# Scores and value products of the sorted pairs in row tiles of 64, each run of 128 small products in two halves

## The diff under test

The sorted pairs no longer use zero padding. Their queries are kept plain (`q_plain`, a view of the same tile) and their turned probabilities in `pts`. The scores of a bucket are now two products, one for each head, each over the head's 64 partitions with 32 stationary columns (queries) and 64 moving ones (keys); the two heads' scores go to two banks, which become full together, after the second half. The value products take each bucket by itself: two row tiles of 64 partitions, 64 stationary columns, 32 moving ones, again into two banks. So each kind has 64 products a pair where it had 32, and these come in two halves of 32 products, with steps of other work between them. ScalarE evicts a bank of queries and one of probabilities in one instruction each instead of two, and the value products in two banks of 512 columns instead of four of 256, all after the second half; VectorE's lower parts likewise. The output product waits for both banks. The memset of `ptz` is gone, and the order of the steps around these is changed as the first hunk shows.

```diff
--- before.py
+++ after.py
@@ -109,25 +109,26 @@
                   ("pv", prev, 0), ("pt", prev, 3), ("pv", prev, 1)]
         elif p % 2 == 0:
             s += [m[0][0], m[1][0], m[0][1], ("kv", p, 0, 0), m[0][2], m[0][3], m[1][1], ("kv", p, 0, 1), m[1][2], m[1][3],
-                  ("kv", p, 1, 0), ("kv", p, 1, 1), ("q", p, 0), ("pt", prev, 0), *mix[0], ("pt", prev, 1), ("pv", prev, 0), ("pv", prev, 1), *mix[1]]
+                  ("kv", p, 1, 0), ("kv", p, 1, 1), ("q", p, 0), ("pt", prev, 0), *mix[0], ("pt", prev, 1), *mix[1]]
 
         if p % 2 == 0:
-            s += [("sorted", p, 0), ("pv", prev, 2), *mix[2], ("sorted", p, 1), ("pv", prev, 3), *mix[3],
+            outs = [[("pv", prev, k)] for k in ((2, 3) if prev < LOCAL_PAIRS else (0, 1))]
+            s += [("sorted", p, 0), *outs[0], *mix[2], *outs[1], ("sorted", p, 1), *mix[3],
                   ("op", prev, 0), ("sorted", p, 2), ("op", prev, 1), ("op", prev, 2), ("sorted", p, 3), ("splitwo", p)]
         else:
             s += [m[0][0], m[1][0], m[0][1], ("kv", p, 0, 0), m[0][2], m[0][3], m[1][1], ("kv", p, 0, 1), m[1][2], m[1][3],
-                  ("kv", p, 1, 0), ("kv", p, 1, 1), ("q", p, 0), ("pt", prev, 0), ("sorted", p, 0), ("pt", prev, 1), ("pv", prev, 0), ("pv", prev, 1),
-                  ("sorted", p, 1), *([("b2",)] if p + 1 == PAIRS else []), ("pv", prev, 2), ("pv", prev, 3), ("sorted", p, 2), *first[0],
+                  ("kv", p, 1, 0), ("kv", p, 1, 1), ("q", p, 0), ("pt", prev, 0), ("pt", prev, 1), ("sorted", p, 0), ("pv", prev, 0), ("sorted", p, 1), ("pv", prev, 1),
+                   *([("b2",)] if p + 1 == PAIRS else []), ("sorted", p, 2), *first[0],
                   ("op", prev, 0), ("op", prev, 1), ("sorted", p, 3), ("op", prev, 2), ("splitwo", p)]
         s += [("ldp", p + 2)] if p + 2 < PAIRS else []
         s += [("splitw", p + 1)] if p + 1 < PAIRS else []
         s += {2: [("turnl", 1), ("choose",)], 3: [("weigh",)], 4: [("cwt", 0)], 5: [("cwt", 1)]}.get(p, [])
-        s += [("q", p, 1), *first[1], ("op", prev, 3), ("s", p, 0), ("v2", p, 0), ("s", p, 1), ("v2", p, 1), ("v2", p, 2), ("v2", p, 3)]
+        s += [("q", p, 1), *first[1], ("op", prev, 3), ("v2", p, 0), ("s", p, 0), ("v2", p, 1), ("s", p, 1), ("v2", p, 2), ("v2", p, 3)]
 
     last = PAIRS - 1
     m = [softmax(last, n) for n in range(2)]
     between = {0: [m[0][0], m[0][1], m[1][0], m[1][1], m[0][2], m[0][3], m[1][2], m[1][3]],
-               3: [("pt", last, 0), ("pt", last, 1)], 4: [("pv", last, 0), ("pv", last, 1)], 5: [("pv", last, 2), ("pv", last, 3)],
+               3: [("pt", last, 0), ("pt", last, 1)], 4: [("pv", last, 0), ("pv", last, 1)],
                6: [("op", last, 0), ("op", last, 1)], 7: [("op", last, 2), ("op", last, 3)]}
     order = [(k, t) for k in range(BLOCKS - 2) for t in range(FTILES)]
     order += [(k, t) for t in range(FTILES) for k in range(BLOCKS - 2, BLOCKS)]
@@ -267,6 +268,7 @@
 
 
         qz = sb("qz", [P, OWN_B, 2, W])
+        q_plain = qz[:].rearrange("p u h q -> p (u h q)")[:, 0:OWN]
         kv = [sb(f"kv{i}", [P, 2 * (OWN + W)]) for i in range(2)]
         still = kv[0][:, 0:P]
         kv_beside = [x[:].rearrange("p (n t) -> p n t", n=2)[:, :, 0:W] for x in kv]
@@ -286,7 +288,7 @@
         xflat = xb[:].rearrange("p n d -> p (n d)")
         pt = xflat[:, 0:4 * BANK]
         yt = xflat[:, 0:DC * OWN].rearrange("p (m t) -> p m t", m=DC)
-        ptz = sb("ptz", [P, OWN_B // 2, 2, 2 * W])
+        pts = sb("pts", [P, 2, OWN_B // 2, W])
         aoh = sb("aoh", [P, OWN], F32R)
         aol = sb("aol", [P, OWN], F32R)
         rt = sb("rt", [P, DUOS, P])
@@ -464,6 +466,13 @@
                     moves[h ^ side].append(move)
             return moves
 
+        def outputs_of(p, k):
+
+            if p < LOCAL_PAIRS:
+                return aoh[:, k * D:(k + 1) * D], aol[:, k * D:(k + 1) * D], psum("pv", p, k)[:, 0:D]
+            hi, lo = (x[:].rearrange("p (w r q) -> p r w q", r=2, q=W)[:, k] for x in (aoh, aol))
+            return hi, lo, psum("pv", p, k).rearrange("p (w q) -> p w q", q=W)
+
         def load_x(eng, k):
 
             n = slice(X_PARTS[k].start, X_PARTS[k].stop)
@@ -584,8 +593,7 @@
                 nc.gpsimd.tensor_tensor(ffn_l[:, k % SLOTS, :], stage[:, k % SLOTS, :], ffn_h[:, k % SLOTS, :].bitcast(F32),
                                         ALU.subtract).then_inc(block_split, 1)
 
-            nc.gpsimd.memset(qz[:], 0.0)
-            nc.gpsimd.memset(ptz[:], 0.0).then_inc(q_zeroed, 1)
+            nc.gpsimd.memset(qz[:], 0.0).then_inc(q_zeroed, 1)
             does = dict(norm=norm, seed=seed, splitw=splitw, splitwo=splitwo, mul=mul, w=w)
             for step in SCHEDULE:
                 if step[0] in does:
@@ -715,30 +723,38 @@
                 full(last, "v2", p, i)
 
             def scores(p, n):
+                if p in SINKS:
+                    sorted_scores(p, n)
+                    return
                 outp = psum("s", p, n)
                 wait_free("s", p, n)
-                if p < LOCAL_PAIRS:
-                    wait_evicted(pe, "q", p, n * FTILES // 4)
-                    wait_kv(p, n)
-                    pe.wait_ge(masks_ready, 1)
-
-                    at = {0: 0, 3: 2}.get(n, 1)
-                    pe.matmul(outp, identr[:], lmask[:, at:at + 4, :].rearrange("p w k -> p (w k)"), start=True, stop=False)
-                    for j in range(4):
-                        w = 4 * n + j
-                        last = pe.matmul(outp[:, j * P:(j + 1) * P], qz[:, 2 * w:2 * w + 2].rearrange("p u h q -> p (u h q)"),
-                                         kv[0][:, window(w)],
-                                         start=False, stop=j == 3)
-                else:
-                    wait_evicted(pe, "q", p, n)
-                    wait_kv(p, n)
-                    for j in (4 * g + i for g in range(4) for i in (0, 2, 1, 3)):
-                        u = 16 * n + j
-                        jj = j // 2 % 2
-                        at = (j // 4 * 2 + j % 2) * 2 * W
-                        last = pe.matmul(outp[jj * DH:(jj + 1) * DH, at:at + 2 * W], qz[:, u].rearrange("p h q -> p (h q)"),
-                                         kv[0][:, u * 2 * W:(u + 1) * 2 * W], start=True, stop=True)
+                wait_evicted(pe, "q", p, n * FTILES // 4)
+                wait_kv(p, n)
+                pe.wait_ge(masks_ready, 1)
+
+                at = {0: 0, 3: 2}.get(n, 1)
+                pe.matmul(outp, identr[:], lmask[:, at:at + 4, :].rearrange("p w k -> p (w k)"), start=True, stop=False)
+                for j in range(4):
+                    w = 4 * n + j
+                    last = pe.matmul(outp[:, j * P:(j + 1) * P], qz[:, 2 * w:2 * w + 2].rearrange("p u h q -> p (u h q)"),
+                                     kv[0][:, window(w)],
+                                     start=False, stop=j == 3)
                 full(last, "s", p, n)
+
+            def sorted_scores(p, n):
+
+                for s in range(2) if n == 0 else ():
+                    wait_free("s", p, s)
+                wait_evicted(pe, "q", p, n)
+                wait_kv(p, n)
+                blocks = BANK // (2 * W) // 2
+                for j in range(n * blocks, (n + 1) * blocks):
+                    for b in range(P // W):
+                        u = 2 * (4 * (j // 2) + b) + j % 2
+                        last = [pe.matmul(psum("s", p, s)[b * W:(b + 1) * W, j * 2 * W:(j + 1) * 2 * W], q_plain[half(s), u * W:(u + 1) * W],
+                                          kv[0][half(s), u * 2 * W:(u + 1) * 2 * W], start=True, stop=True) for s in range(2)]
+                for s in range(2) if n == 1 else ():
+                    full(last[s], "s", p, s)
 
             def turn_probs(p, n):
                 wait_free("pt", p, n)
@@ -748,23 +764,38 @@
                 full(last, "pt", p, n)
 
             def outputs(p, k):
+                if p in SINKS:
+                    sorted_outputs(p, k)
+                    return
                 outp = psum("pv", p, k)
                 wait_free("pv", p, k)
                 wait_evicted(pe, "v2", p, k)
-                wait_evicted(pe, "pt", p, k if p < LOCAL_PAIRS else k // 2)
+                wait_evicted(pe, "pt", p, k)
                 for j in range(4):
                     w = 4 * k + j
                     for s in range(2):
-                        if p < LOCAL_PAIRS:
-                            probs = pt[:, w * P:(w + 1) * P].rearrange("p (u h q) -> p h u q", u=2, h=2)[:, s]
-                        else:
-                            probs = ptz[:, w, :, s * W:(s + 1) * W]
+                        probs = pt[:, w * P:(w + 1) * P].rearrange("p (u h q) -> p h u q", u=2, h=2)[:, s]
                         last = pe.matmul(outp[half(s), j * 2 * W:(j + 1) * 2 * W], v2[:, w, half(1 - s)], probs, start=True, stop=True)
                 full(last, "pv", p, k)
 
+            def sorted_outputs(p, k):
+
+                for r in range(2) if k == 0 else ():
```

(41 more changed lines are left out.)

## What the kernel has to compute

```python
xn = _layernorm(x)
q, k, v = heads of xn @ w_q and xn @ w_kv            # 16 heads of 64; 4 local, 12 sorted; 64 buckets of 32 tokens
# local heads: each bucket attends to its own and both neighbouring buckets, then softmax and product with v
# sorted heads:
feats = jnp.concatenate([bq.sum(2), bk.sum(2)], axis=-1)
R = jax.nn.softmax(jax.nn.relu(jnp.einsum('bud,bdv->buv', feats, W)), axis=-1)
bk_r = jnp.einsum('buv,bvtd->butd', R, bk)
bv_r = jnp.einsum('buv,bvtd->butd', R, bv)
bk2 = jnp.concatenate([bk_r, bk], axis=2)            # 64 keys for each bucket of 32 queries
bv2 = jnp.concatenate([bv_r, bv], axis=2)
dots2 = jnp.einsum('buie,buje->buij', bq, bk2) * dh ** (-0.5)
attn2 = jax.nn.softmax(dots2, axis=-1)
sink_out = jnp.einsum('buij,buje->buie', attn2, bv2)
out = concatenate([local_out, sink_out]) @ w_out + b_out
# beside it a mixture of 64 experts (top 8) and 2 shared ones on xn
return x + out + ffn
```

## Baseline

| | |
|---|---|
| median of 3 runs | 486.2 us (485.68 to 486.38) |
| the profiled execution | 484.64 us, span 483.1 us |
| spans of the 8 cores | 479.9 to 483.1 us, granted clock 0.995 to 1.000 |
| PE busy | 468.1 us (97%), 3589 matmul records |
| DVE busy | 331.0 us (69%) |
| ACT busy | 280.0 us (58%) |
| POOL busy | 113.9 us (24%) |
| chain that ended last | PE 84%; DVE 7%; issue 3%; ACT 2%; DMA 2% |
| score products of sorted pairs (L739) | 384 records, 13.8 us busy |
| value products of sorted pairs (L762, from ptz) | 384 records, 14.3 us busy |

### One profiled run, no edit

How to read it: one execution, slowest core, us unless ns; L and a number is a source line. 1 busy time by engine, 2 the same in 40 slices (tenths; PEclk the granted TensorE clock), 3 DMA queues, 4 the chain that set the end, 5 groups by cost and what they waited for, 6 DMA issues and landing times.

```text
span 483.1 us, 10977 instructions; the slowest of 8 cores (479.9 to 483.1 us)
## 1 busy us (share of the span) xinstructions
PE 468.1 (97%) x3589; PEld 399.6 (83%) x3589; DVE 331.0 (69%) x602; ACT 280.0 (58%) x506; POOL 113.9 (24%) x105
## 2 busy tenths in 40 slices
PE   8899899999999999999999999999999999999994
PEld 8787798988889898898878888888788888888873
DVE  3857778887879868795752425667676677766664
ACT  2657248656686575866776455555555555555542
POOL 4274205004040130301331222222222222222200
PEclk9899999999999999999999999999999999999999
DMA  8943201001010010030120111111111112110003
GB/s 206 303 127 115 79 1 45 2 2 47 2 45 1 2 45 1 3 89 2 26 63 23 31 58 43 45 44 55 55 45 44 45 51 60 44 43 23 1 1 87
DMA packets 12726, 24.28 MB, mean 50 GB/s; under 512 B 1152, under 2 KB 5376, under 8 KB 12544
## 3 DMA queue, kind: packets, MB, share of 16 engines
q1 hardware_dynamic: 12096, 22.42, 15.8%
q10 hardware_dynamic: 576, 1.17, 1.0%
HBM read 20.44 MB, written 1.05 MB: 44 GB/s over the span
## 4 chain that ended last, share of the span: by engine, by line
PE 84%; DVE 7%; issue 3%; ACT 2%; DMA 2%; DVEq 0%; POOL 0%; ACTq 0%; POOLq 0%
PE ps L599 23%; PE ps L601 22%; PE ps L600 22%; PE ps L684 5%; PE ps L762 4%; PE ps L714 3%; PE ps L739 2%; DMA xb<-in_x 2%; PE ps L747 2%; PE ps L729 1%; DVE stats L1043 1%; DVE pr L1133 1%; DVE rmax L1131 1%; PE ps L786 1%; DVE rsum L1142 1%
## 5 line engine op out<-in xcount | busy, mean ns | idle before, releaser
L1003 ACT ACTIVATE slots_l<-ps,consts 128x512 f32<-128x512 f32 x80 | 55.0, 689 | 94.3 <-PE ps L601 93.4
L584 POOL TENSOR_TENSOR mixed_l<-rows_x,mixed_h 128x512 fp32r<-128x512 f32 x40 | 51.8, 1298 | 171.9 <-ACT mixed_h L994 171.9
L1256 DVE TENSOR_TENSOR slots_l<-slots_l 128x512 f32<-128x512 f32 x64 | 44.3, 692 | 55.2 <-ACT slots_l L1003 55.2
L1262 DVE TENSOR_TENSOR wl<-slots_l,wh 128x512 fp32r<-128x512 f32 x80 | 54.9, 686 | 30.5 <-ACT wh L1014 30.5
L599 PE MATMUL ps<-wh,mixed_h 128*128 128x512 f32 x160 | 63.0, 394 | 2.1 <-DVE wl L1262 1.9
L599 PE MATMUL ps<-xh,mixed_h 128*128 128x512 f32 x160 | 62.7, 392 | 0.0
L601 PE MATMUL ps<-wh,mixed_l 128*128 128x512 f32 x160 | 62.6, 391 | 0.0
L600 PE MATMUL ps<-wl,mixed_h 128*128 128x512 f32 x160 | 62.6, 391 | 0.0
L601 PE MATMUL ps<-xh,mixed_l 128*128 128x512 f32 x160 | 62.5, 391 | 0.0
L600 PE MATMUL ps<-xl,mixed_h 128*128 128x512 f32 x160 | 62.3, 389 | 0.0
L579 POOL TENSOR_TENSOR pr<-pr,rinv 128x512 f32<-128x512 f32 x20 | 20.8, 1044 | 150.9 <-DVE rinv L1144 150.9
(11 more groups left out here) (151 smaller groups left out, 946.0 us busy)
## 6 DMA issues: line engine op xcount, KB each, us to landing
rows_x<-in_block_w SPq DMA_DIRECT2D x40, 256.0 KB, 2.6
wst<-in_pair_w SPq DMA_DIRECT2D x8, 512.0 KB, 6.0
rows_x<-slots_l SPq DMA_DIRECT2D x32, 64.0 KB
featw<-in_feat_w SPq DMA_DIRECT2D x1, 1536.0 KB, 18.9
slots_l<-in_x SPq DMA_DIRECT2D x2, 512.0 KB, 13.4
acc<-in_own SPq DMA_DIRECT2D x1, 1024.0 KB, 21.1
out<-acc SPq DMA_DIRECT2D x4, 256.0 KB, 3.0
consts<-in_consts ACTq DMA_DIRECT2D x1, 566.0 KB, 13.3
```

Of the source, the lines that this page charges most:

```text
L584: nc.gpsimd.tensor_tensor(ffn_l[:, k % SLOTS, :], stage[:, k % SLOTS, :], ffn_h[:, k % SLOTS, :].bitcast(F32), ALU.subtract).then_inc(bloc ...
L1003: nc.scalar.activation(hid[:, n % 2, :], psum("h", k, t), ACT.Silu, bias=bias[:, k:k + 1]).then_inc(*free_of(("h", k, t)))
L1256: nc.vector.tensor_tensor(src, src, cwb[:, r % 2, t * FT:(t + 1) * FT], ALU.mult).then_inc(hid_scaled, 1)
L1262: nc.vector.tensor_tensor(gw[:, n % 2, :], hid[:, n % 2, :], gh[:, n % 2, :].bitcast(F32), ALU.subtract).then_inc(g_ready, 1)
```

## Measured

Change in run time: +1.3%.

The kernel after took 492.3 us (median of 5 runs, 491.75 to 493.74), the kernel before 486.08 us beside it; the ratio is 1.0133, 95% interval 1.0119 to 1.0147. It is slower by 6.2 us.

A forecast was written before the change was run, and what follows sets the result against it. The prediction took TensorE to bound the sorted pairs; savings of 2.2 us (scores), 2 us (values) and 0.5 us (zero-padded tile), against 1 us of softmax waits, were summed to about -3.5 us: 482.7 us, range 476.5 to 493.

The forecast's parts named there:

- the side that was given a chance of one in four: Whole kernel: the change makes it slower than before, chance 0.25, against 0.63 for faster and 0.12 for within 0.2%.
- TensorE bounds the stage, so its work sets the time: Sorted pairs: TensorE instructions follow almost without a gap, so the end moves by what the small products cost it.
- A score record costs 15 ns at most, 2.2 us saved in all: Score runs: 64 records at 15 ns or less, taken as 0.9 us against 1.08, over 12 runs -2.2 us.
- Values: the two row tiles load side by side, 14 ns a record, 2 us saved: Value runs: if both row tiles load in parallel, a run takes 0.9 us, another -2 us.
- The feared opposite: Value runs: 64-column loads stay serial at 28 ns, 1.8 us a run, 9 us more; 493 us, no separate chance given.
- The wait for the zero-padded tile goes, 0.5 us: TensorE in the sorted pairs: its wait for the zero-padded probabilities tile disappears, saving 0.5 us.
- ScalarE loses evictions off the path: ScalarE: one of two evictions for each query and probability bank goes, off the path, with no time counted.
- Later scores cost 1 us in waits for softmax: Sorted pairs: the first scores become full one run later, which may cost 1 us in waits for softmax.

## Review

### Why the prediction was wrong

The forecast was 482.7 us, a little faster; measured were 492.3 us, 6.2 us slower than before. The time lies just inside the stated range of 476.5 to 493 us, on the side that was given a chance of one in four, but by luck: the range reached so far for a cost of the value products' work, and that cost did not come.

The main cause is when the results of the new value products become ready in the schedule, not the work of the products. Their two banks need both banks of turned probabilities, are claimed together, become full together after the second half, and are evicted together. With the value products alone changed the kernel took 492.04 us, as much as with all of the change, and in the six sorted pairs TensorE's idle time grew by 6.0 us and its busy time by 0.7; with all of the change kept and only the order of the steps changed, so that more work stands between these products and their consumers, it took 487.17 us, which takes back 5.1 of the 6.2 us.

Point by point:

- **TensorE bounds the stage, so its work sets the time.** Half right, and the step that failed. TensorE was 97% busy before, and the forecast counted its work, with a single term for new waits, 1 us for the later scores. It put the value products' joint readiness at nothing: no term for output products and mixing that wait for two banks evicted together, none for the claim of two banks at once, none for the turning of probabilities moved ahead. TensorE's busy time did not grow: 467.6 us with 768 more records, 468.1 before. But its waits of the kinds that the change touches grew from 4.7 to 12.4 us. Nor was the wait for the zero-padded tile the only one of the old kernel here, as the forecast had it: the turning of probabilities waited 0.9 us for softmax in all, and there the wait grew. Where TensorE waited almost nowhere, the order had just enough slack; the change spent it.
- **A score record costs 15 ns at most, 2.2 us saved in all.** Right in kind, too small: a run of 64 records took 0.79 us instead of 1.08 for 32, 12 ns a record, 12 x 0.29 = 3.5 us saved. With only the scores changed the six sorted pairs took 175.9 us instead of 179.8, and the kernel 484.06 instead of 485.94 us.
- **Values: the two row tiles load side by side, 14 ns a record, 2 us saved.** The size was off: 17 ns a record, 1.07 us a run against 1.08, nothing saved, so this term of 2 us is missing. The feared opposite, loads one after the other at 28 ns and 9 us more, did not come either, although its total, 493 us, lies near the measured one. The Trainium skill, TensorEngine Tiling (Array Packing), Key Properties, says that different tiles can load weights and multiply in parallel; 17 ns for a record of 64 stationary columns on row tiles, against the 28 ns that such a record took on all 128 rows, agrees with it in part.
- **The wait for the zero-padded tile goes, 0.5 us.** Right: it had 0.7 us and is gone.
- **ScalarE loses evictions off the path.** Right about the work, 280.0 to 265.8 us busy, and nothing came of it. The evictions that count now came late and in one lump, behind all of a pair's value products: two of 512 columns on ScalarE, 1.09 us, then two on VectorE, 1.29 us, with one projection of TensorE of 1.7 us to cover them. Before, only two of 256 columns, 0.66 and 0.76 us, had to be done, and that while the rest was computed. The output products and mixing waited 4.5 us for them, 1.2 us before. The Trainium skill, TensorEngine Tiling (Array Packing), PSUM Bottleneck, warns that tiling speeds up TensorE but not the emptying of PSUM. The trace agrees in that the evictions became what TensorE waits for; but here ScalarE's total fell, and it was the time at which they could begin that hurt.
- **Later scores cost 1 us in waits for softmax.** The mechanism was right, the place and the size were not. In the sorted pairs it is nearly hidden: with only the readiness of the scores made late, no product changed, the pairs took 180.0 us instead of 179.8. Behind the last pair it isn't: softmax there stands ahead of the activation of the first expert blocks on ScalarE and VectorE, TensorE waits 2.0 us instead of 0.8 for its lower part, and on 5 of 8 cores the clock falls to half for 3.4 us behind it. This alone made the kernel 488.75 us, 2.8 us more.
- **Not in the forecast:** the second turning of probabilities right behind the first, which the joint claim of both banks asks for (waits for softmax 0.9 to 2.2 us in all, and still 2.0 with only the value products changed); the claim of two banks at once (1.5 us for banks that mixing had not given back); and TensorE standing still inside a run of scores for nothing that the profile shows (called issue), 1.4 us.

The forecast's own terms (-2.2, -2, -0.5 and +1) add up to -3.7, not -3.5, which changes nothing. The measured sum: 3.5 us saved by the scores and 7.7 us more of these waits make 4.2 us lost, and the half clock adds up to 1.7 on the cores that have it: 5.9 of the 6.2 us. The parts do not add up exactly: with only the scores changed the time moved by -1.9 us and with only the value products by +6.1, which gives 4.2, so 2 us come only with both. They lie in the six sorted pairs, where the two parts give -3.9 and +6.7 us and the whole change +4.8. Which waits they are was not tried. Nor was it tried to change the readiness of the value products without their form; that their form is harmless rests on the equal length of their runs, on their loss showing as idle time, and on what the order gave back.

With the order changed and the last pair's scores moved ahead of the transposes, all of the change took 485.26 us, 0.9988 of before (0.9978 to 0.9998). With only the scores changed and the same move the kernel took 482.54 us, 0.9930 (0.9913 to 0.9948). So the scores' gain of 3.5 us on TensorE was real, and 3.3 us of it were left once the wait at the first expert blocks was down to 1.1 us. The move was not tried on the kernel before, but the gain is not the move's: it lies in the six sorted pairs, 176.1 us instead of 179.8, and the stretch behind them took 237.5 instead of 237.8.

### What to carry to other kernels

When a change regroups outputs into other banks, write down for each consumer when its input becomes ready and how much work of the bounding engine stands in between, before and after; a forecast from the busy time of an engine that is 97% busy is blind to that. When a run is done in two halves and its results are told full only after the second, nothing can begin on the first half early. Look also at the seam to the next stage: here the pairs hid the late scores, and the seam didn't.

### What the runs showed of the hardware

- After a wait of TensorE of 2.0 us at the first expert blocks the granted clock fell to half for 3.4 us on 19 of 32 cores (four kernels: after, with its order changed, with only the scores changed, and with only the scores told full late); after waits of 0.8 to 1.15 us at the same place on none of 32 (before, only the value products changed, and the two with the last pair's scores moved ahead). Half speed for 3.4 us is 1.7 us lost: with the order of after changed, the stretch behind the pairs took 237.8 us on the four cores without it and 239.2 to 239.5 on the four with it. The Trainium skill, TensorE: Matmul & The Clock Gate, What's actually happening, describes the throttled clock as the default that activity lifts; the trace agrees in that it shows both levels, 1.00 and 0.50, and the lower one behind idle time.
- With 32 stationary and 64 moving columns on row tiles of 64, float32 records came 12 ns apart over a run of 64. In all five kernels that have these runs, on all 8 cores, a hole of 0.5 to 1.2 us opened at one and the same place, the second run of the first sorted pair behind 60 of its 64 records, with nothing that released it in the profile; on some cores a smaller one, up to 0.4 us, opened in the second run of pair 5. The cause stays open. In the profile of after:

```profile
102.95 0.82 PE L754 MATMUL ps<-kv,qz 64*32 64x64 f32 x60
104.74 0.30 PE L754 MATMUL ps<-kv,qz 64*32 64x64 f32 x4 [0.96 <-issue]
```
